# Feed-forward stage: the power of a block's variance moves from the next block's first slot to the block's own last slot on GpSimd

## The edit

`inverse_deviation` of block `(l, b)`, with its wait for `vare_done`, is called in slot 7 of block `(l, b)`, as the first instruction of that slot on GpSimd. Before, it was called in slot 0 of the next block. The other engines' programs, and the order of all other work on GpSimd, stay.

```diff
             def step(m, l, b, j):
                 prior = before(l, b)
-                if prior and j == 0:
-                    inverse_deviation(*prior)
                 if prior and j == 1:
                     residual(*prior)
+                if l < NL - 1 and j == KH - 1:
+                    inverse_deviation(l, b)
                 if l < NL - 1 and b == 0 and j == 6:
```

## The program it belongs to

```python
x = L0_attn_hidden_states
xn = _layernorm(x, axis=-1)
x = x + _L0_attn_ref(xn, ...) + _L0_ffn_ref(xn, ...)

def _layernorm(x, g, b):
    mu = jnp.mean(x, axis=-1, keepdims=True)
    var = jnp.mean(jnp.square(x - mu), axis=-1, keepdims=True)
    return (x - mu) * jax.lax.rsqrt(var + LN_EPS) * g + b
for i in range(N_BLOCKS):            # 6
    h = gelu(einsum('bsd,hd->bsh', x, w1) + b1)     # 256 -> 1024
    x = einsum('bsh,dh->bsd', h, w2) + b2 + x       # 1024 -> 256
    if i < N_BLOCKS - 1:
        x = _layernorm(x, LN_G[i], LN_B[i])
```

## The kernel as it stood

| what | value |
|---|---|
| median of three runs | 1487.15 us |
| the profiled execution: time, span | 1487.29 us, 1485.5 us |
| granted TensorE clock, mean | 0.986 |
| busy share of the span: TensorE, VectorE, ScalarE, GpSimd | 95%, 78%, 79%, 72% |
| between 140 and 240 us, 100 us: TensorE, VectorE, ScalarE, GpSimd busy | 96.94, 73.04, 81.52, 70.23 us |
| between 600 and 640 us (last layer, no layer norm), 40 us: TensorE busy | 40.00 us |
| between 115 and 640 us, 525 us: TensorE busy | 510.16 us |
| the power on GpSimd | 20 times, 1018 ns each in the median |

### One profiled run, no edit

The page is one execution under the profiler, slowest core; times in us unless marked ns, Lnnn a source line. Parts: engine busy times, 40 slices in busy tenths (PEclk is TensorE's granted clock), DMA queues, the critical chain, the costliest instruction groups (busy, mean ns, idle before and its releaser), DMA issues.

```text
span 1485.5 us, 27134 instructions
## 1 busy us (share of the span) xinstructions
PE 1407.4 (95%) x9432; PEld 1194.0 (80%) x9432; DVE 1154.2 (78%) x2366; ACT 1180.1 (79%) x1973; POOL 1074.3 (72%) x754
## 2 busy tenths in 40 slices
PE   6689999999999999977999999999999999999996
PEld 5578888888888888975788888888888888888885
DVE  6936777777776767427989898989898989898985
ACT  5668788787888787726888888888888888888882
POOL 2446767767676767405878798879887988888886
PEclk9799999999999999998999999999999999999999
DMA  4069575464573663635534243535353534353434
GB/s 166 15 181 296 170 235 174 142 228 145 179 229 110 227 178 122 204 96 169 142 93 155 95 157 108 152 97 157 107 152 98 157 107 148 102 157 106 145 85 142
DMA packets 120088, 220.17 MB, mean 148 GB/s; under 512 B 20176, under 2 KB 40912, under 8 KB 118352
## 3 DMA queue, kind: packets, MB, share of 16 engines
q1 hardware_dynamic: 119952, 218.44, 47.5%
HBM read 157.57 MB, written 60.82 MB: 147 GB/s over the span
## 4 chain that ended last, share of the span: by engine, by line
PE 51%; DVE 2%; ACT 1%; DMA 0%; issue 0%; SPq 0%; DVEq 0%; ACTq 0%
PE mix_pab L514 23%; PE mix_py L801 11%; PE mix_pt L779 4%; PE mix_po L819 4%; PE mix_po L820 4%; PE mix_po L821 4%; DVE mix_xt L530 1%; DMA mix_srow<-cs_rows 0%; DVE mix_acc L1070 0%; DVE xt L530 0%; PE mix_pt L832 0%; DVE mix_acc L1058 0%; DVE mix_py L1029 0%; DVE mix_dec L1014 0%; ACT xt L879 0%
## 5 line engine op out<-in xcount | busy, mean ns | idle before, releaser
L709 POOL TENSOR_TENSOR mix_dec<-mix_dec,gmat 128x768 f32<-128x768 f32 x192 | 352.7, 1853 | 131.5 <-ACT mix_dec L907 71.9
L1014 DVE SCALAR_TENSOR_TENSOR mix_dec<-mix_srow,tokpar,mix_floor 128x128 f32<-128x128 f32 (+1 forms) x768 | 236.4, 374 | 7.6 <-DMA mix_srow<-cs_rows 7.6
L1453 PE MATMUL mlp_p<-mlp_w2hi,mlp_hhi 128*128 128x256 f32 x768 | 219.2, 285 | 1.2 <-DVE mlp_u L1580 1.2
L514 PE MATMUL mix_pab<-xhi,mix_whi 128*128 128x512 f32 x496 | 204.7, 413 | 15.1 <-DMA mix_wlo<-w_split 11.6
L1455 PE MATMUL mlp_p<-mlp_w2hi,mlp_hlo 128*128 128x256 f32 x768 | 216.9, 282 | 0.0
L1454 PE MATMUL mlp_p<-mlp_w2lo,mlp_hhi 128*128 128x256 f32 x768 | 216.5, 282 | 0.0
L1479 ACT ACTIVATE mlp_p<-mlp_p,mlp_b1c 128x512 f32<-128x512 f32 x192 | 127.5, 664 | 110.7 <-PE mlp_p L514 110.3
L514 PE MATMUL mix_pab<-xhi,mix_wlo 128*128 128x512 f32 x496 | 196.9, 397 | 0.0
L514 PE MATMUL mix_pab<-xlo,mix_whi 128*128 128x512 f32 x496 | 196.6, 396 | 0.0
L1568 DVE TENSOR_TENSOR mlp_hlo<-mlp_p,mlp_hhi 128x512 fp32r<-128x512 f32 x192 | 128.7, 682 | 80.9 <-ACT mlp_hhi L1483 80.9
L801 PE MATMUL mix_py<-mix_dec,mix_xtok 128*64 128x256 f32 (+1 forms) x2048 | 188.3, 331 | 3.3 <-ACT mix_xtok L938 2.7
(11 more groups left out here) (147 smaller groups left out, 3747.3 us busy)
## 6 DMA issues: line engine op xcount, KB each, us to landing
mix_srow<-cs_rows SPq DMA_DIRECT2D x192, 256.0 KB, 4.8
dec_units<-mlp_unit SPq DMA_DIRECT2D x64, 384.0 KB, 4.3
mix_dec<-dec_units SPq DMA_DIRECT2D x32, 768.0 KB, 8.2
mlp_srow<-cs_rows SPq DMA_DIRECT2D x64, 256.0 KB, 6.1
mlp_wraw<-w_xz SPq DMA_DIRECT2D x31, 256.0 KB, 3.3
w_split<-mlp_bhi SPq DMA_DIRECT2D x31, 256.0 KB, 2.1
w_split<-mlp_wraw SPq DMA_DIRECT2D x31, 256.0 KB, 2.5
mix_whi<-w_split SPq DMA_DIRECT2D x31, 256.0 KB, 4.7
```

Source lines behind the costliest of these rows:

```text
L514: last = pe.matmul(dst, w[:, k, :], x[:, k, cols], start=(i == 0), stop=(i == len(passes) - 1))
L709: pool.tensor_tensor(d, d, g, ALU.mult).then_inc(g_done, 1)
L1014: last = dve.scalar_tensor_tensor(ring(c, b)[:, s, h, k], srow[:, b, h, i], tokpar[:, tile, HPT * c + h:HPT * c + h + 1], floor[:, 0:1].br ...
L1453: pe.matmul(dst, hhi[:, j, k], w2hi[:, j, :], start=(j == 0 and t % 2 == 0), stop=False)
```

## On the chip

Change in run time: -1.1%.

With the change the kernel takes 1472.22 us (median of four runs, 1471.3 to 1472.71), against 1488.04 us for the kernel before (four runs, 1486.52 to 1491.8): ratio 0.9889, 95% interval 0.9869 to 0.9909, so 13.5 to 19.5 us less. The span of the profiled execution goes from 1485.5 to 1470.7 us, 14.8 us less, at the same granted clock of 0.986.

A forecast was written before the change was run, and what follows sets the result against it. TensorE was taken to set the feed-forward stage's pace; its 13.6 us of waits before the transposes, less about half a microsecond for new waits, gave 1487.15 - 13.1 = 1474.0 us, range 1470.5 to 1482.0 us.

The forecast's parts named there:

- TensorE sets the pace, and its wait before the transposes is what can be won.: Feed-forward stage: TensorE bounds it; its only sizeable idle time is 13.6 us, in 10 waits before the normalised rows' transposes.
- Only the boundaries behind blocks 0 and 1 count.: Last GpSimd slot: only these blocks have split plus decay product, 10 blocks in five layers; elsewhere one 0.74 us split.
- 13.6 us less half a microsecond for new waits: 1474.0 us.: Whole kernel: nearly all TensorE waiting before the transposes goes, less waits appearing elsewhere: 1487.15 - 13.1 = 1474.0 us.
- Normalising then takes 2.35 us or more, and the transposes find their data.: VectorE at block boundaries: normalising starts some 3.4 us earlier, so even sharing time with the split it finishes in time.
- The strongest way to the other side: GpSimd stands still for the variance and holds up its background work.: All 20 blocks: late stores cost ScalarE and VectorE 1.2 us each block, 24 us; near 1497.5 us; no separate chance.

## Review

### Why the prediction was right

The main cause of the gain: before the change, GpSimd took the power of a block's variance behind a weight split (1.29 us) and a product with the decay matrix (1.84 us), VectorE could normalise only after it, and TensorE, which sets the pace of the stage, stood still before the transposes ten times, 13.6 us in all. With the power ahead of the two, that wait is gone, and the stage is 15.9 us shorter (572.5 to 556.6 us). It was shown from both sides: with the power left in its old place and the two pieces cut to a few columns each (the rest of their work left out), the kernel took 1472.92 us; with the power moved only where these two pieces stood in front of it, it took 1472.45 us; the change has 1472.22 us, the kernel before 1486.98 to 1488.04 us.

- *TensorE sets the pace, and its wait before the transposes is what can be won.* Right. Idle time of TensorE in the stage fell by 13.74 us, and the time between its first and last projection by 15.9 us.
- *Only the boundaries behind blocks 0 and 1 count.* Right, by the kernel that moved the power only there. At the other ten, VectorE waited about 0.5 us for the power before, and TensorE arrived 1.2 us or more after the normalised rows were ready.
- *13.6 us less half a microsecond for new waits: 1474.0 us.* Right in kind, slightly too careful: 13.1 us of gain forecast, 15.8 us measured between the medians (1488.04 and 1472.22 us). No new wait of TensorE came up, and every wait that goes takes 0.2 us more with it than its idle time: TensorE is busy 2.16 us less over ten boundaries. Matmuls that follow each other start 0.23 us apart while each lasts 0.40 us, so the last one before a wait shows its tail of 0.17 us (by the profile, which models the ends of matmuls); and the four transposes after a wait take 0.66 us, without one 0.60 us. That makes 0.23 us a wait.
- *Normalising then takes 2.35 us or more, and the transposes find their data.* The conclusion held, by luck: the term was mis-sized. Behind blocks 0 and 1 normalising took 3.4 to 4.8 us, since it now runs while GpSimd works off the pair. Behind block 0 it ends only 0.1 us before TensorE arrives; 2.35 us would have left 2.2 us or more. I took the duration over from a place where one GpSimd instruction ran beside it, said "or more" without a bound, and compared only its earlier start with TensorE's wait. With the power delayed by one more microsecond the kernel took 1484.73 us, and with it placed between the split and the product 1484.75 us: both kept about 2 us of the gain.
- *The strongest way to the other side: GpSimd stands still for the variance and holds up its background work.* It does stand still, 8.7 us in ten waits, but TensorE inherits nothing: GpSimd's wait for ScalarE in front of the split shrank from 18.5 to 1.7 us at the same time.

### What to carry to other kernels

When an engine off the critical path has a small instruction in the middle of its queue that others wait for, look at what stands in front of it: putting a 1.02 us instruction ahead of 3.1 us of background work gave back 1% here without removing any work. Only places where the engine that sets the pace really waits count; ten of the twenty moves were worth nothing. And when an earlier start on VectorE runs into GpSimd work, price the instruction by its duration beside that work (3.4 to 4.8 us here), not by the one at its old place (2.35 us) or alone (1.38 us), and follow it to its end: the margin left may be a tenth of a microsecond.

### What the runs showed of the hardware

Normalising on VectorE and background work on GpSimd hardly shared time: VectorE's instructions finished only when GpSimd's instruction beside them was through. At the boundary behind block 0 of layer 1, in the kernel with the change, GpSimd and VectorE show:

```profile
214.86 1.29 POOL L1367 TENSOR_TENSOR mlp_wraw<-mlp_wraw,mlp_bhi 128x512 fp32r<-128x512 f32 x1
216.12 1.89 POOL L1373 TENSOR_TENSOR mlp_unit<-mlp_unit,gmat 128x768 f32<-128x768 f32 x1
217.96 1.35 POOL L1367 TENSOR_TENSOR mlp_oraw<-mlp_oraw,mlp_bhi 128x512 fp32r<-128x512 f32 x1
...
215.36 4.42 DVE L1598 TENSOR_SCALAR mlp_u<-mlp_u,mlp_mv,mlp_rstd 128x256 f32<-128x256 f32 x4
```

A view of the instructions that touch the same tile, 213.5 to 221 us (durations in ns: shortest, median, longest), gives the four apart:

```profile
L1598 DVE TENSOR_SCALAR mlp_u<-mlp_u,mlp_mv,mlp_rstd x4: 400/1162/1931, 215.4 to 219.4; 128x256 f32<-128x256 f32 x4
```

The longest, 1.93 us, is about as long as the product on GpSimd (1.89 us); the last starts at 219.4 us, when GpSimd's third instruction has ended (219.31 us), and only then do 0.4 us suffice. So each of the three GpSimd instructions let about one normalising instruction through. GpSimd lost little: the product took 1.89 instead of 1.84 us. With GpSimd idle nearly throughout, in the kernel with the pair cut short, all four took 1.38 us. Behind blocks 2 and 3, where GpSimd has less work, the change made them slower too, 1.8 to 2.2 instead of 1.4 to 1.8 us, without cost, for TensorE comes 4.6 us or more behind the variance.

The Trainium skill, "SBUF — State Buffer", section "Who interferes with whom", says that VectorE and GpSimd share a pair of ports to the on-chip memory as an exclusive lock, that `tensor_scalar` can take it in its two-port modes, and that the one who issues first holds it for the whole instruction while "the other **fully blocks** (not throttle)". The durations of 1.93 and 1.38 us agree with it. No run isolates this lock as the mechanism, nor shows which mode `tensor_scalar` ran in; the runs show the dependence on GpSimd's instructions and their ends.
